# Layer 0 attention: paired key and value projections, inverse sums packed into two fp16 parts, the eighth unit of exponentials added on TensorE

### Which function is being tuned?

```python
def _fixed_split_attention(x, w_q, w_k, w_v, w_o):
    B, S, _ = x.shape
    q = (x @ w_q.T).reshape(B, S, NH, HD).transpose(0, 2, 1, 3)
    k = (x @ w_k.T).reshape(B, S, NKV, HD).transpose(0, 2, 1, 3)
    v = (x @ w_v.T).reshape(B, S, NKV, HD).transpose(0, 2, 1, 3)
    n_rep = NH // NKV
    k = jnp.repeat(k, n_rep, axis=1)
    v = jnp.repeat(v, n_rep, axis=1)
    C = S // SPLIT
    kc = k.reshape(B, NH, C, SPLIT, HD)
    vc = v.reshape(B, NH, C, SPLIT, HD)
    scale = HD ** (-0.5)
    scores = jnp.einsum('bhqd,bhckd->bhcqk', q, kc) * scale
    w = jax.nn.softmax(scores.astype(jnp.float32), axis=-1).astype(q.dtype)
    chunk_out = jnp.einsum('bhcqk,bhckd->bhcqd', w, vc)
    sum_w = w.sum(axis=-1, keepdims=True)
    combined = (chunk_out * sum_w).sum(axis=2)
    total = sum_w.sum(axis=2)
    out = combined / (total + 1e-09)
    out = out.transpose(0, 2, 1, 3).reshape(B, S, NH * HD)
    return out @ w_o.T
```

### What was edited?

Keys and values of two heads are now projected together (128 columns of weights instead of 64 or of a doubled 64), so that a key head lies in the lower or the upper partitions by its number; the table of slots follows. The doubled key weights and the GpSimd copies that made them are gone. The inverse of the chunk sums is split by ScalarE and GpSimd into an fp16 leading part and an fp16 rest that lie in one tile, which one fp16 matmul per block spreads out where an fp32 one did. GpSimd adds seven of the eight units of exponentials, and the matmul that sums over chunks takes the eighth as a second term. The calls in a slot stand in a new order on all four engines.

```diff
+        far_even = flat2[D:P, 14 * BANK:15 * BANK].bitcast(F16).rearrange("p (g k) -> p g k", g=NKV // 2)
+        far_odd = wk_dup[0:D].rearrange("p k c -> p (k c)").bitcast(F16).rearrange("p (g k) -> p g k", g=NKV // 2)
+
+        def far_keys(g):
+
+            return (far_odd if g % 2 else far_even)[:, g // 2, :]
...
+        SUMMED = U - 1
...
-        SHARED = {1: ("key", 2, 1), 3: ("value", 1, 0), 5: ("key", 3, 0), 7: ("key", 3, 1), 9: ("value", 2, 0),
-                  11: ("value", 3, 0), 21: ("key", 0, 0), 23: ("key", 0, 1), 25: ("key", 1, 0), 27: ("key", 1, 1),
-                  29: ("value", 0, 0), 31: ("key", 2, 0)}
+        SHARED = {1: ("key", 2, 0), 3: ("key", 2, 1), 7: ("value", 2, 0), 9: ("value", 2, 1), 25: ("key", 0, 0), 27: ("key", 0, 1),
+                  29: ("value", 0, 0), 31: ("value", 0, 1)}
...
+            def two_parts(h):
+
+                pool.wait_ge(zhi_ready, h + 1)
+                if h:
+                    pool.wait_ge(zb_psum, h)
+                nc.gpsimd.tensor_tensor(zinv_two[:], zinv[:], zinv_hi[:], ALU.subtract).then_inc(ztwo_ready, 1)
...
             permute(0)
-            for h in range(-4, SLOTS):
+            for h in range(-4, SLOTS + 1):
+                if 0 <= h < SLOTS:
+                    sum_units(h, 1)
                 if 0 <= h + 3 < SLOTS:
                     q_rest(h + 3)
-                if h >= 0:
-                    sum_units(h, 1)
+                if 0 <= h - 1 < SLOTS:
+                    two_parts(h - 1)
+                if 0 <= h < SLOTS:
                     sum_units(h, 2)
                     sum_units(h, 3)
                     sum_units(h, 4)
                     sum_units(h, 5)
                     sum_units(h, 6)
-                    sum_units(h, 7)
...
-                    nc.scalar.copy(kst[:, g, cols], ps[:, 7, :])
-                    if i:
-                        nc.scalar.copy(far_keys[D:P, g, :], ps[D:P, 7, :])
-                    nc.scalar.copy(kst2[0:D, g, cols], ps[0:D, 7, :]).then_inc(k_hi, 1)
+                        act.wait_ge(st_psum, ((b - 1) * 2 * NH + NH + 4 * (g + 1) + 4) * U)
+                    for kv in (g, g + 1):
+                        whole = ps[near(kv), 7, :]
+                        nc.scalar.copy(kst[near(kv), kv, cols], whole)
+                        if i:
+                            nc.scalar.copy(far_keys(kv), whole)
+                        last = nc.scalar.copy(kst2[0:D, kv, cols], whole)
+                    last.then_inc(k_hi, 1)
...
-                    nc.scalar.copy(V[:, g].rearrange("p u d -> p (u d)"), ps[:, 7, :]).then_inc(v_ready, 1)
+                        act.wait_ge(pv_psum, ((b - 1) * NH + NH // 2 + 2 * (g + 1) + 2) * U)
+                    nc.scalar.copy(V[:, g:g + 2, 4 * i:4 * i + 4, :].rearrange("p g u d -> p u g d"),
+                                   ps[:, 7, :].rearrange("p (u g d) -> p u g d", u=4, g=2)).then_inc(v_ready, 1)
...
+            def leading_inverse(h):
+
+                act.wait_ge(zinv_ready, h + 1)
+                if h == 0:
+                    act.wait_ge(chunks_ready, 1)
+                if h:
+                    act.wait_ge(ztwo_ready, h)
+                nc.scalar.mul(zinv_hi[:], zinv[:], lower[:, 0:1]).then_inc(zhi_ready, 1)
...
                     exps(h, 2)
+                if 0 <= h - 1 < SLOTS:
+                    leading_inverse(h - 1)
+                if here:
                     exps(h, 3)
-                    exps(h, 4)
-                    exps(h, 5)
                 if shared_of(h) is not None:
                     copy_shared(h)
+                if here:
+                    exps(h, 4)
                 if h % 2 == 0 and pair_left(h) is not None:
                     output(pair_left(h))
                 if here:
+                    exps(h, 5)
+                if pair_asked(h) is not None:
+                    whole_queries(pair_asked(h))
+                if here:
                     exps(h, 6)
                     exps(h, 7)
...
-                    nc.tensor.matmul(ps[:, 7, :], wk_dup[:, g, :], hperm[:, i * BANK:(i + 1) * BANK], start=True,
-                                     stop=True).then_inc(k_psum, 1)
+                    nc.tensor.matmul(ps[:, 7, :], wt[:, col["k"] + g * D:col["k"] + (g + 2) * D], hperm[:, i * BANK:(i + 1) * BANK],
+                                     start=True, stop=True).then_inc(k_psum, 1)
                 else:
-                    wv = wt[:, col["v"] + g * D:col["v"] + (g + 1) * D]
-                    for u in range(U):
-                        last = nc.tensor.matmul(ps[:, 7, u * D:(u + 1) * D], hperm[:, u * P:(u + 1) * P], wv, start=True,
-                                                stop=True)
+                    wv = wt[:, col["v"] + g * D:col["v"] + (g + 2) * D]
+                    for u in range(4):
+                        last = nc.tensor.matmul(ps[:, 7, u * P:(u + 1) * P], hperm[:, (4 * i + u) * P:(4 * i + u + 1) * P], wv,
+                                                start=True, stop=True)
...
             def sum_chunks(h):
 
                 pe.wait_ge(sum_ready, h + 1)
+                pe.wait_ge(e_ready, (h + 1) * U)
                 if h:
                     pe.wait_ge(zinv_ready, h)
                 bank_free(h + 1)
                 if h + 2 < SLOTS:
                     pe.wait_ge(mt_ready, h + 3)
-                for j in range(4):
-                    last = nc.tensor.matmul(ps[32 * j:32 * j + 32, 7, P:2 * P], chunk_rows[:], sums[h % 2][:, j * P:(j + 1) * P],
-                                            start=True, stop=True)
+                parts = [sums[h % 2]] + [weights_of(h)[:, u] for u in range(SUMMED, U)]
+                for n, part in enumerate(parts):
+                    for j in range(4):
+                        last = nc.tensor.matmul(ps[32 * j:32 * j + 32, 7, P:2 * P], chunk_rows[:], part[:, j * P:(j + 1) * P],
+                                                start=(n == 0), stop=(n == len(parts) - 1))
                 last.then_inc(z_psum, 1)
 
             def spread_inverse(h):
 
-                pe.wait_ge(zinv_ready, h + 1)
+                pe.wait_ge(ztwo_ready, h + 1)
                 if h:
                     pe.wait_ge(p_ready, h * 4)
                 for j in range(4):
-                    last = nc.tensor.matmul(ps[:, 5, j * P:(j + 1) * P], row_chunks[:, j, :], zinv[:], start=True, stop=True)
+                    last = nc.tensor.matmul(ps[:, 5, j * P:(j + 1) * P], spread_rows[:, j, :], zinv_two[:], start=True, stop=True)
...
+                quarter(h, 0)
                 if here:
                     turned_scores(h, 0)
-                    turned_scores(h, 1)
                 if 0 <= h + 1 < SLOTS:
                     turn_maxima(h + 1)
+                if here:
+                    turned_scores(h, 1)
                 if more:
                     scores(h + 2, 1)
                 fill(h, 0)
                 if h == SLOTS + 3:
                     up(0)
                     up(1)
-                quarter(h, 0)
                 quarter(h, 1)
-                quarter(h, 2)
                 if h == SLOTS:
                     turn_x(1, 0)
                 if late:
                     sum_chunks(h - 1)
-                if h == SLOTS:
-                    turn_x(1, 1)
                 if more:
                     scores(h + 2, 2)
                 fill(h, 1)
                 if here:
                     turned_scores(h, 2)
                     turned_scores(h, 3)
+                if shared_of(h) is not None:
+                    project_shared(h)
+                quarter(h, 2)
+                if h == SLOTS:
+                    turn_x(1, 1)
+                if more:
+                    scores(h + 2, 3)
+                if here:
+                    turned_scores(h, 4)
+                    turned_scores(h, 5)
                 if late:
                     spread_inverse(h - 1)
                 if h == SLOTS:
@@ -1859,18 +1916,11 @@
                     route_tokens(0)
                     route_tokens(1)
                     route_tokens(2)
-                if here:
-                    turned_scores(h, 4)
-                    turned_scores(h, 5)
-                if more:
-                    scores(h + 2, 3)
-                if shared_of(h) is not None:
-                    project_shared(h)
-                if h % 2 and pair_left(h) is not None:
-                    project_output(pair_left(h))
                 if pair_asked(h) is not None:
                     queries(h)
                 fill(h, 2)
+                if h % 2 and pair_left(h) is not None:
+                    project_output(pair_left(h))
                 if here:
                     turned_scores(h, 6)
                     turned_scores(h, 7)
```

More of the change, by code:

```diff
@@ L37, in gated_layers @@
     F16_MAX = 65504.0
+    SPREAD = 16.0
     names = [("q", w_q), ("k", w_k), ("v", w_v), ("o", w_o), ("qkv", w_qkv), ("o1", w_o1)]
@@ L79, in gated_layers @@
         zinv = sb("zinv", [P, P])
```

(103 more changed lines are left out.)

1 line of the change is left out of this document (removed).

### What did one profiled run look like?

How to read it: one execution, slowest core, us unless ns; L and a number is a source line. 1 busy time by engine, 2 the same in 40 slices (tenths; PEclk the granted TensorE clock), 3 DMA queues, 4 the chain that set the end, 5 groups by cost and what they waited for, 6 DMA issues and landing times.

```text
span 2664.7 us, 45015 instructions
## 1 busy us (share of the span) xinstructions
PE 2510.6 (94%) x15496; PEld 1166.2 (44%) x15496; DVE 2209.0 (83%) x2596; ACT 1795.5 (67%) x3520; POOL 1668.9 (63%) x1429
## 2 busy tenths in 40 slices
PE   6899999999999999999999998999998899898987
PEld 3344444444344444444444435666675333343433
DVE  5488999898998999998989987887987777777774
ACT  5566666666666666676666666778888666666663
POOL 1288998888988888988889885000002555455455
PEclk9999999999999999999999999999999999999999
DMA  4000000000000000000000002000000000000000
GB/s 100 0 1 1 1 1 1 1 1 1 1 1 1 1 1 1 1 1 1 1 1 1 1 1 65 1 9 2 1 2 1 1 1 9 1 9 1 9 1 9
DMA packets 29350, 16.36 MB, mean 6 GB/s; under 512 B 8648, under 2 KB 28232, under 8 KB 29128
## 3 DMA queue, kind: packets, MB, share of 16 engines
q1 hardware_dynamic: 29128, 13.49, 2.0%
HBM read 11.39 MB, written 2.10 MB: 5 GB/s over the span
## 4 chain that ended last, share of the span: by engine, by line
PE 77%; DVE 11%; ACT 7%; issue 5%; POOL 0%; DMA 0%; SPq 0%; DVEq 0%; ACTq 0%; POOLq 0%
PE ps L1591 17%; PE ps L1556 8%; PE ps L1557 7%; PE ps L1533 6%; PE ps L1579 5%; PE ps L1922 4%; PE ps L1519 2%; PE ps L1692 2%; DVE big L1049 2%; PE ps L1654 2%; PE ps L1656 2%; PE ps L1655 2%; PE ps L1569 2%; PE ps L1633 2%; PE ps L1635 2%
## 5 line engine op out<-in xcount | busy, mean ns | idle before, releaser
L455 POOL TENSOR_TENSOR att_t<-att_t,big 128x512 f32<-128x512 f32 x768 | 989.9, 1289 | 124.3 <-ACT big L682 14.2
L682 ACT ACTIVATE big<-ps 128x512 f32<-128x512 f32 x1024 | 556.1, 595 | 297.4 <-PE ps L1557 294.3
L1035 DVE TENSOR_REDUCE negm<-ps 128x16 f32<-128x1024 f32 x512 | 617.7, 1206 | 35.9 <-PE ps L1534 34.7
L1049 DVE TENSOR_TENSOR big<-big,ps 128x1024 f32<-128x1024 f32 x512 | 610.7, 1214 | 29.8 <-PE ps L1579 28.9
L1591 PE MATMUL ps<-big 128*64 128x512 f32 x2048 | 496.6, 606 | 0.0
L1556 PE MATMUL ps<-qhi,kst 128*128 128x512 f16 x1024 | 392.8, 384 | 5.5 <-ACT big L682 4.7
L1557 PE MATMUL ps<-q,kst 128*128 128x512 f16 x1024 | 390.1, 381 | 0.0
L536 POOL TENSOR_TENSOR att_t<-att_t,vbd 128x512 f32<-128x512 f32 (+1 forms) x192 | 195.7, 1048 | 154.7 <-ACT vbd L895 154.6
L1273 DVE TENSOR_REDUCE negm<-ps 128x1 f32<-128x128 f32 (+7 forms) x256 | 189.3, 752 | 75.4 <-PE ps L1761 71.3
L674 ACT ACTIVATE q<-ps 32x128 f16<-32x128 f32 x512 | 136.6, 267 | 156.4 <-PE ps L1544 151.9
L444 POOL TENSOR_TENSOR q<-big,qhi 64x512 f16<-64x512 f32 x128 | 147.5, 1152 | 147.5 <-ACT qhi L664 147.1
(11 more groups left out here) (246 smaller groups left out, 4668.8 us busy)
## 6 DMA issues: line engine op xcount, KB each, us to landing
x_sb<-in_L_attn_hidden_states SPq DMA_DIRECT2D x4, 512.0 KB, 4.9
big<-in_L_ffn_W SPq DMA_DIRECT2D x8, 256.0 KB, 3.0
big<-in_L_ffn_w SPq DMA_DIRECT2D x4, 512.0 KB, 5.9
big<-in_L_ffn_w SPq DMA_DIRECT2D x8, 256.0 KB, 6.3
out_x<-x_sb SPq DMA_DIRECT2D x4, 512.0 KB, 3.2
big<-in_L_attn_Wqkv SPq DMA_DIRECT2D x1, 768.0 KB, 7.7
big<-in_L_attn_w_q SPq DMA_DIRECT2D x1, 512.0 KB, 5.3
big<-in_L_attn_w_o SPq DMA_DIRECT2D x1, 512.0 KB, 7.2
```

Of the source, the lines that this page charges most:

```text
L455: last = nc.gpsimd.tensor_tensor(w, e[:, 0] if u == 1 else w, e[:, u], ALU.add)
L682: nc.scalar.activation(weights_of(h)[:, u, :], ps[:, 2 + u % 2, :], ACT.Exp).then_inc(e_ready, 1)
L1035: nc.vector.tensor_reduce(negm[h % 2][:, t, 0:16], s_ps.rearrange("p (u c r) -> p c u r", u=U, c=NCH), mybir.AxisListType.XY, ALU.max, neg ...
L1049: nc.vector.tensor_tensor(e, e, ps[:, 5, :].unsqueeze(1).to_broadcast([P, 2, BANK]), ALU.mult).then_inc(p_ready, 1)
```

### How long did it take before?

| what | value |
|---|---|
| time, median of 3 runs (lowest to highest) | 2668.28 us (2664.69 to 2668.31) |
| profiled execution, its time / its span | 2666.43 us / 2664.7 us |
| TensorE (PE), busy | 2510.6 us, 94% |
| VectorE (DVE), busy | 2209.0 us, 83% |
| ScalarE (ACT), busy | 1795.5 us, 67% |
| GpSimd (POOL), busy | 1668.9 us, 63% |
| mean granted TensorE clock | 0.99 |

### What was expected?

TensorE was taken to set the pace in layer 0's attention. Savings of 26, 18 and 15 us, together 59 us, less 15 us for new waits gave 44 us less: 2624 us, range 2600 to 2660 us.

### Did it help?

Faster: a run takes 1.8% less time than it did.

The changed kernel takes 2617.72 us (median of 4 runs, 2616.86 to 2623.95) against 2668.3 us before: a ratio of 0.9817, 95% interval 0.9801 to 0.9832, or 50.6 us less. The profiled execution is the slowest of the four (2623.95 us, span 2622.1 us).

What follows compares the result with a forecast made beforehand.

Steps and rivals of the forecast that it cites:

- Spreading the inverse: Layer 0 slots: spreading costs 0.95 us; four fp16 matmuls with weight loads estimated at 0.35 us, so 0.6 us saved.
- The second term of the chunk sums: Layer 0 slots: the second term adds about 0.4 us on TensorE, leaving net 0.2 us, times 128 slots: 26 us.
- Paired projections: Layer 0 on TensorE: 16 of 32 key projections go, 18 us; value projections use half as many matmuls, 15 us.
- New waits: Layer 0: inverses passing three engines with an exponential held behind, and key copies ahead of the fifth exponential, cost 15 us.
- that engine was to have room enough: Layer 0 attention: VectorE, at 90%, has room for a slot 4% shorter.
- moving calls gains little: Layer 0 attention: TensorE is busy 199.45 of 200 us, so only what leaves its list counts, without new waits.
- GpSimd loses adds and stays off the path: Layer 0 attention: GpSimd, busy 174.77 of 200 us, loses a seventh of its adds and stays off the path.

### Why was the prediction right in sign and size, and where it was not?

The prediction was 44 us less, 2624 us with 2600 to 2660 us as the range; the change brought 50.6 us, 2617.72 us. The main cause is as forecast: in the loop of layer 0 TensorE has less to do in each of 128 slots, above all because the inverse sums are spread by fp16 matmuls (0.22 us a slot) instead of fp32 (0.95 us). With the fp32 inverse put back alone the kernel took 2692.94 us, 75 us more and above the kernel before. The fp16 inverse needs the new order of the calls to pay: with all operations new and the old order on every engine the kernel took 2763.91 us, with a wait of about 1.05 us a slot for the inverse.

- **Spreading the inverse, forecast 0.6 us saved a slot: mis-sized, 0.73.** The four fp16 matmuls take 0.22 us with their weight loads, where the prediction allowed 0.35. The Trainium skill, page "FP8 and Floating Point Precision", section "TensorE Precision Notes", states that true fp32 takes four passes through the array; the trace agrees (0.95 to 0.22 us, a factor of 4.3).
- **The second term of the chunk sums, forecast 0.4 us more: mis-sized, 0.24.** The prediction took about the 0.43 us of the group in its row as the price, but that is the length of a modelled group with its tail; the second term starts 0.24 us behind the first. Four fp32 matmuls with 32 columns of weights, one to each group of 32 output partitions, cost a quarter of the 0.95 us that four with 128 columns took. The Trainium skill, page "TensorE: Matmul & The Clock Gate", section "Why this matters for your kernels", has such small matmuls run at once when each output lies in its own 32 partitions; these distances agree.
- **Paired projections, forecast 33 us: mis-sized, 0.22 us a slot or 28.5 us over 128.** The prediction took the busy time of a key projection, 1.13 us with its tail, where the distance between starts is 0.96 us. Put alone into the kernel before, which took 2666.07 us, the pairs made it slower (2678.89 us): in one of its slots six copies on ScalarE held VectorE, whose add to x was slow as well, and TensorE waited 1.14 and 3.22 us. What the pairs bring in the new order was not measured by a run of its own; the 28.5 us are what left TensorE's list.
- **New waits, forecast 15 us: 21 us (0.17 us a slot), and elsewhere.** They were expected at the exponentials. The wait list of the changed kernel has them mainly at the scores, for VectorE's maxima, though that engine was to have room enough (the same wait took 5.2 us in 9 times before). The longest of them stand behind a slow add of VectorE, which the last section tells of. TensorE's waits, 400 to 1000 us:

```profile
PE ps L1579 <- DVE negm L1080: 10.7, 22, 1.5
PE ps L1602 <- ACT big L708: 2.7, 4, 0.7
PE ps L1618 <- ACT q L700: 1.6, 2, 0.8
```

- **A term that was missed: the products cost 0.17 us a slot more, 22 us over 128.** The new order cuts them into three runs a slot where there were two. With the third run put back behind the second, products fell to 3.73 us again, which shows that the cutting is what costs.
- **The step that holds only in part: that moving calls gains little because TensorE hardly waited, and only what leaves its list counts.** By itself the new order did gain nothing: with it, the pairs and the eighth unit, but the fp32 inverse, the kernel took 2692.94 us. But the prediction gave the order no price at all, and the changed kernel needs it. With one call of two product matmuls put back to its old place the kernel took 2696.71 us, 79 us more, although TensorE had 0.17 us a slot less of products. VectorE then idled 1.24 us ahead of the reciprocal, and the next scores waited 0.87 us for its maxima. The order does not shorten TensorE's list, but it is what lets the shorter list count.
- **That GpSimd loses adds and stays off the path: right by the changed kernel's list of waits, but it hides a condition.** With GpSimd adding all eight units the kernel took 2669.49 us, 52 us more. TensorE's list was shorter, but its chunk sums waited for GpSimd's sum. Giving the eighth unit to TensorE is thus a part of the gain, where the prediction booked it as a cost.

The sum came out near the truth because errors offset one another. Spreading (0.13 us a slot) and the second term (0.16) were forecast too dear; the missed 0.17 of the products, 0.04 of the projections and 0.05 more of waits took most of that back. The parts do not add up one by one either: each of two parts undone alone costs 75 and 52 us, and the whole brought 50.6.

### What carries over to other kernels?

When two engines that take their lists in order are both nearly full, as TensorE (97%) and VectorE (93%) are in 700 to 900 us here, price a change twice: by what leaves the list of the busier one, and by how much of its work stands between each request and the answer that comes back through the others. A longer way of a small operand (here the inverse through three engines, about 2.4 us from the sums to the spreading in the old order) is free only if that much other work is put in between. Take the price of a matmul from the distance between starts, and leave an operation on the busiest engine, as the eighth unit here, if that keeps a neighbour from becoming the one it waits for.

### What did the runs show of the hardware beyond that?

- Runs of fp32 products between fp16 work cost more than their records. In the changed kernel eight records take 1.87 us (715.23 to 717.10) and four take 1.01 us (718.50 to 719.51): 0.215 us for each further record and about 0.15 us for each run. Twelve records took 2.72 us in the kernel before (716.68 to 719.40), which fits.
- A wait can cost a second time through the clock. With the paired projections alone put into the kernel before, TensorE idled 1.14 us and 3.22 us shortly after one another, and the granted clock was 0.50 (1.2 GHz) from 541.4 to 548.2 us, as the windows view shows; it fell while TensorE stood in the second wait. It was 0.50 as well behind the other two waits of this length in that run; behind one of them twelve records of products took 5.32 us (924.84 to 930.16) in place of 2.72. With all operations new and every engine in the old order, TensorE waited about 1.05 us in nearly every slot, and the window of 400 to 1000 us shows 1.00.

```profile
541.40:548.20 6.80, 4.81 (x12) 1.34 (x14) 5.33 (x5) 2.26 (x4) 2.67 (x3) 0.50 0.00 0
```

- A VectorE add can be held up by a GpSimd add. VectorE's add of the gated product to x (two operands in SBUF, 128 by 512) took a median of 1608 ns in the changed kernel and 693 ns before. The order of the calls does not decide it: with the fp32 inverse put back in the new order the median was 940 ns, with all operations new in the old order 1020 ns. In all eight traces the add took 691 to 693 ns, or ended about 0.55 us behind the end of the add that GpSimd was at when it started, whichever came later: with 0.26 us of GpSimd's add left it took 0.82 us, with 0.51 us left 1.06, with 1.06 us left 1.61. Seven of its eight times in the changed kernel it started with 1.06 to 1.19 us left, and took 1.60 to 1.73 us; before, six of eight started with 0.03 to 0.16 us left. What that costs stands in the slot at 704 us of the changed kernel (VectorE, then TensorE):

```profile
704.26 1.60 DVE L1105 TENSOR_TENSOR x_sb<-x_sb,vbd 128x512 f32<-128x512 f32 x1
705.79 1.21 DVE L1080 TENSOR_REDUCE negm<-ps 128x16 f32<-128x1024 f32 x1
```

```profile
707.05 0.39 PE L1579 MATMUL ps<-kst,qhi 64*128 64x512 f16 x1 [1.16 <-DVE negm L1080]
```

The maxima stand behind the slow add, and TensorE waits for them. With an add of 0.69 us they could have started about 0.9 us sooner, an estimate from the two lengths. From 200 us to the end of the loop TensorE waited over 1 us just seven times, 9.1 us together, each time behind one of these seven adds. In the kernel before it did so once, behind the one add that took 1.31 us. No run moved or removed the add, so what a better place for it would bring is not shown.
